# Projection pieces in place of unread products in the lead-in of a block-sparse attention

**Profile.** The page is one execution under the profiler, slowest core; times in us unless marked ns, Lnnn a source line. Parts: engine busy times, 40 slices in busy tenths (PEclk is TensorE's granted clock), DMA queues, the critical chain, the costliest instruction groups (busy, mean ns, idle before and its releaser), DMA issues.

```text
span 145.1 us, 3162 instructions; the slowest of 8 cores (143.6 to 145.1 us)
## 1 busy us (share of the span) xinstructions
PE 133.8 (92%) x1108; PEld 116.0 (80%) x1108; DVE 97.2 (67%) x343; ACT 85.0 (59%) x182; POOL 46.8 (32%) x79
## 2 busy tenths in 40 slices
PE   5987999999999999999999978999989898989982
PEld 4745998988999999999996667877787877768741
DVE  0577989896556677777554889768685969594032
ACT  4116787474526473236987766768676565647840
POOL 8451361683478902000545755041110110000000
PEclk9999999999999999999999999999999999999997
DMA  4799991000000000039590330300210000000002
GB/s 84 197 306 301 292 366 45 0 0 2 5 0 2 0 0 5 0 108 318 160 287 0 88 88 5 88 0 2 55 38 0 2 5 0 0 5 0 0 5 72
DMA packets 3683, 10.63 MB, mean 73 GB/s; under 512 B 682, under 2 KB 1460, under 8 KB 3284
## 3 DMA queue, kind: packets, MB, share of 16 engines
q1 hardware_dynamic: 3504, 10.41, 24.5%
q10 hardware_dynamic: 164, 0.02, 0.1%
HBM read 5.75 MB, written 0.26 MB: 41 GB/s over the span
## 4 chain that ended last, share of the span: by engine, by line
PE 61%; DVE 21%; DMA 4%; issue 4%; ACT 3%; POOL 3%; SPq 1%; DVEq 0%; ACTq 0%
PE banks L1049 59%; DVE junk L976 6%; DMA x_tok<-x_dram 4%; DVE actT L887 2%; POOL ln L612 1%; DVE stats L769 1%; DVE gt L816 1%; DVE zs L826 1%; DVE x_tok L872 1%; PE banks L1273 1%; POOL zl L639 1%; POOL qs L726 1%; DVE carry L834 1%; DVE moments L748 0%; DVE nm L986 0%
## 5 line engine op out<-in xcount | busy, mean ns | idle before, releaser
L976 DVE CUSTOM_DVE_ANT_0 junk<-banks,mask 128x384 f32<-128x384 f32 x64 | 31.7, 553 | 4.0 <-PE banks L1049 4.0
L531 ACT ACTIVATE sil<-banks,pack 128x384 f32<-128x384 f32 (+1 forms) x32 | 16.7, 527 | 21.6 <-PE banks L1049 21.5
L1049 PE MATMUL banks<-xh,W1s 128*128 128x384 f32 (+1 forms) x128 | 25.6, 321 | 0.3 <-DVE actT L887 0.2
L448 ACT ACTIVATE experts<-banks 128x512 f32<-128x512 f32 x32 | 18.3, 599 | 10.3 <-PE banks L1049 10.1
L887 DVE SCALAR_TENSOR_TENSOR actT<-banks,pack,sil 128x384 f32<-128x384 f32 (+1 forms) x32 | 17.3, 548 | 7.1 <-ACT sil L531 6.7
L1049 PEld LDWEIGHTS banks<-xh,W1s 128*128 128x128 f32 x128 | 19.5, 190 | 1.2 <-ACT xh L411 0.5
L1049 PE MATMUL banks<-experts,actT 128*128 128x128 f32 x160 | 20.4, 276 | 0.0
L1049 PEld LDWEIGHTS banks<-experts,actT 128*128 128x128 f32 x160 | 19.4, 191 | 0.2 <-issue 0.2
L1049 PE MATMUL banks<-xl,W1s 128*128 128x384 f32 (+1 forms) x64 | 14.7, 311 | 0.6 <-DVE xl L781 0.6
L872 DVE SCALAR_TENSOR_TENSOR x_tok<-banks,w,x_tok 128x128 f32<-128x128 f32 x40 | 11.8, 345 | 4.5 <-PE banks L1049 3.8
L616 POOL TENSOR_TENSOR W1s<-experts,W1s 128x512 fp32r<-128x512 f32 x7 | 9.1, 1305 | 13.9 <-ACT W1s L403 12.2
(11 more groups left out here) (222 smaller groups left out, 250.0 us busy)
## 6 DMA issues: line engine op xcount, KB each, us to landing
experts<-experts_dram SPq DMA_DIRECT2D x7, 384.0 KB, 12.2
W1s<-kz SPq DMA_DIRECT2D x1, 1536.0 KB, 7.0
W1s<-W1s SPq DMA_DIRECT2D x1, 1536.0 KB, 7.3
pack<-pack_dram SPq DMA_DIRECT2D x1, 1028.0 KB, 15.0
kz<-ks SPq DMA_DIRECT2D x8, 78.0 KB
W1s<-ks SPq DMA_DIRECT2D x8, 78.0 KB
pack<-pack_dram SPq DMA_DIRECT2D x1, 578.5 KB, 8.5
x_tok<-x_dram SPq DMA_DIRECT2D x1, 320.0 KB, 6.3
```

Source lines behind the costliest of these rows:

```text
L448: S.activation(pT[:, n % 8, :], bank[score_bank(n)[0]], ACT.Exp, bias=e_["otherm"] if PARTS[i // 2] == "other" else 0.0).then_inc(p_ready, 1)
L531: S.activation(sil[:, u % 2, 0:n], bank[2 * (u % 2)][:, 0:n], ACT.Silu, bias=b1[:, j, e:e + 1]).then_inc(sil_ready, 1)
L976: V.tensor_tensor_reduce(junk[:, 2 * (n % 2) + m, :].rearrange("p (k n) -> p k n", k=3), mine, mask1[:, tile, :].rearrange("p (k n) -> p k ...
L1049: return pe.matmul(o, l, r_, start=first, stop=last, **k)
```

**Timings so far.**

- time, median of 3 runs: 147.04 us (146.84 to 147.08)
- profiled execution: 146.87 us
- its span, slowest core (all cores): 145.1 us (143.6 to 145.1)
- PE busy: 133.8 us (92%), 1108 products
- DVE busy: 97.2 us (67%)
- ACT busy: 85.0 us (59%)
- POOL busy: 46.8 us (32%)
- chain that ended last: PE 61%, DVE 21%, DMA 4%, issue 4%
- mean granted TensorE clock of the cores: 0.993 to 1.000

**Reference program.**

```python
xn = _layernorm(x)
qkv = xn @ c_attn_w + c_attn_b              # 16 heads of 8 columns
k_str = every 4th key; fk = concat(k_str, the block's own 64 keys)
w = einsum("bhnqd,bhnkd->bhnqk", q, fk) * scale + mask
w = softmax(w)
x = x + (w @ fv) @ c_proj_w + c_proj_b + (fft(xn) @ w_freq -> ifft, real) + bias
```

**Modification.** Counted over the list of steps: the two unread products beside A step 2 and the two beside A step 3 of the first unit go. The pieces K(1,3) and K(0,3) change places, and K(2,3) moves from behind the first unit's M to ahead of its N. K(2,2) moves from ahead of the second unit's A step 2 to behind the first unit's S step 0. On DVE alone the first unit's M (the sum `qm`) goes ahead of A step 0 of the second unit. The banks of the steps are reassigned: K(2,3) stays in bank 7, K(2,2) moves from bank 7 to bank 6.

```diff
-BUSY, BESIDE = 4, (0, 0, 2, 2)
+BUSY = 4
...
-LEAD_MB = (6, 7, 6, 7, 4, 5, 6, 7, 4, 7, 4, 5, 6, 4, 6, 7, 7)
+LEAD_MB = (6, 7, 6, 7, 4, 5, 6, 7, 4, 7, 4, 6, 5, 4, 7, 6)
...
 def late_steps():
-    steps = [("K", 0, 2), ("K", 1, 2), ("A", 0, 0), ("A", 0, 1), ("V", 0, 1), ("A", 0, 2), ("K", 0, 3), ("A", 0, 3),
-             ("K", 1, 3), ("K", 2, 1), ("N", 0, 0), ("A", 1, 0), ("M", 0, 0), ("K", 2, 3), ("A", 1, 1), ("K", 2, 2)]
+    steps = [("K", 0, 2), ("K", 1, 2), ("A", 0, 0), ("A", 0, 1), ("V", 0, 1), ("A", 0, 2), ("K", 1, 3), ("A", 0, 3),
+             ("K", 0, 3), ("K", 2, 1), ("K", 2, 3), ("N", 0, 0), ("A", 1, 0), ("M", 0, 0), ("A", 1, 1)]
...
         steps += [("S", u, 0)]
+        steps += [("K", 2, 2)] * (u == 0)
         steps += [("A", u + 1, 3)] * more
...
+def sums_first(steps):
+
+    at = steps.index(("A", 1, 0))
+    assert steps[at + 1] == ("M", 0, 0)
+    return steps[:at] + [steps[at + 1], steps[at]] + steps[at + 2:]
...
         @block.vector
...
-            wk.run(layer1, GAP_STEPS + STEPS)
+            wk.run(layer1, GAP_STEPS + sums_first(STEPS))
...
         @block.tensor
...
-                    if n < len(BESIDE):
-                        busy(BESIDE[n], AB[n % 2][0])
```

**Outcome.** The edit cost 1.4% of the run time.

| | before | changed |
|---|---|---|
| time, median (lowest to highest) | 146.94 us (146.76 to 147.08), 4 runs | 149.19 us (148.40 to 149.46), 4 runs |
| ratio | | 1.014 (95% interval 1.009 to 1.019) |
| profiled execution | 146.87 us, span 145.1 | 148.40 us, span 146.6 |
| PE, DVE busy on the slowest core | 133.8, 97.2 us | 134.7, 97.2 us |
| mean granted clock of the cores | 0.993 to 1.000 | 0.964 to 1.000 |

The changed kernel is slower, by 1.4%. The ratio, and the counts and spans of cores in the table of experiments, leave out disturbed runs, in which one die's cores took longer at a lower clock (here that of 149.29 us), while the medians have them.

A forecast was written before the change was run, and what follows sets the result against it. VectorE's maxima set the pace where the change acts, TensorE from about 92 us. The second unit's maxima were to end 0.65 to 0.85 us earlier; taking 0.65, 147.04 - 0.65 = 146.4 us, likely between 145.9 and 147.1.

The forecast's parts named there:

- two waits of VectorE's: Before first unit's A steps 2 and 3, VectorE idles 0.41 and 0.44 us; removing both wins about 0.9 us with surrounding gaps.
- making the first sum ahead of the second unit's maxima: VectorE's 0.41 us sum put first: S steps start earlier, second unit's first maxima some 0.7 us later, partly lost anyway.
- What is won before it should stay won: From about 92 us TensorE is the limit; the change takes no read product out there, so earlier gains should remain.
- the new idle stretch of TensorE ahead of the second unit's third scores: Ahead of the second unit's A step 2, TensorE gets a new idle stretch of about 1 us.
- the way to the slower side: Unread products gone plus new idle stretch: TensorE's granted clock halves, giving 148.2 us; chance of any slower outcome 0.14.
- both of its causes: For TensorE's clock falling to half: the unread products gone, and a new idle stretch of about 1 us.
- The price of 1.8 us for one slice of 3.6 us at half clock: TensorE's granted clock falling from 1.00 to half for one 3.6 us slice costs about 1.8 us.

**Why the prediction was wrong, point by point.**

The measured outcome: the change took the kernel from 146.94 to 149.19 us; the forecast was 146.4, range 145.9 to 147.1. The main cause is TensorE's granted clock. It fell from 2.4 to 1.2 GHz on 18 of 24 core executions, against 0 of 304 for the kernel before; in the traced execution the falls began between 81.1 and 87.0 us. A core that fell had a mean span of 145.99 us, one that kept its clock 144.27, and the time is that of the slowest of eight. Two parts of the change open the door, each by itself. With only the unread products beside the first unit's scores left out of the kernel before, 19 of 48 fell, those of the traced execution at 81.1 to 83.2 us, and it took 148.13 us. With these products kept and the rest of the change made, 22 of 48 fell, those of the traced execution at 87.6 to 88.9 us, behind a new idle stretch of TensorE of 1.4 us, and it took 149.27 us. With the products kept and VectorE's sum in its old place the stretch was 0.20 us, none of 96 fell, and it took 146.75 us.

- **Right: leaving out the unread products ends two waits of VectorE's, about 0.9 us by the first unit's last maximum.** It was 1.03 us in the changed kernel, and 1.16 us at the second unit's sum when only they were left out.
- **Wrong: making the first sum ahead of the second unit's maxima delays the first of them by some 0.7 us, part of which would have been lost anyway, so the last of them still ends 0.65 to 0.85 us earlier.** This is the step that failed in the sum. VectorE waited 0.59 us for the sum's products, 0.42 us passed in the sum and 0.18 us behind it, 1.2 us in all ahead of the first maximum, and the last maximum was held up 0.26 us by the piece moved ahead of it. The maxima ended 0.49 us earlier only. The forecast gave the moved piece no cost. Counted to the second unit's sum, the earlier first sum cost 0.33 us with the piece in its old place, the moved piece nothing with the sum in its old place, and the two together 1.23 us (13.50, 13.17 and 14.40 us from the four unread products ahead of the first scores, against 13.19 in the kernel before).
- **Missed: what GpSimd does when its piece moves.** The piece projected behind the first scores of the other kind (step S) was joined at 89.95 to 90.67 us, just as VectorE wrote the second unit's addends; the first addend took 0.73 us in place of 0.17, which gave the last 0.49 us back. With the join made to wait, the addend took 0.17 us, and cores at full clock were 0.52 us shorter. The Trainium skill, page "SBUF — State Buffer", section "SBUF: two separate sides", says that VectorE, in its 2-port modes, shares a pair of ports with GpSimd, and that the instruction that starts first holds it to its end. The trace agrees: the addend started 0.03 us behind the join and ended 0.04 us behind it; in which mode it ran the trace does not show.
- **The sum without the clock** is thus zero: 1.16 us won by the products, 1.2 us lost by the moves, and spans of 144.27 us against 144.38 on cores that kept the clock. "What is won before it should stay won" was right: with only the products left out, cores at full clock were 1.03 us shorter (143.35 against 144.38). But in the changed kernel nothing was left to keep.
- **Undersized: the new idle stretch of TensorE ahead of the second unit's third scores.** It was forecast at about 1 us and measured 1.43.
- **Undervalued: the clock.** It stood in the forecast as the way to the slower side, at 148.2 us, with a chance of 0.14 for any slower outcome, and named by both of its causes. That chance was the worse error. The full clock in every stretch of the kernel before was read as room to spare; it was full because of the products that nothing reads. The price of 1.8 us for one slice of 3.6 us at half clock matches the mean of the fallen cores (145.99 against 144.27 is 1.7) by luck. In the traced execution, counted from the four unread products to a core's end, three cores with 3.4 us at half clock took 0.8, 0.9 and 1.3 us more than the cores at full clock (67.0 us), one with 6.8 us took 1.4 more, and one with 10.2 us (core 3, 81.1 to 91.4 us) took 2.5 more. A single slice was priced too high, and falls that last longer were not in the forecast. The Trainium skill, page "TensorE: Matmul & The Clock Gate", section "Why this matters for your kernels", warns of idle gaps between bursts of products above a certain length. The later falls came behind a gap of 1.4 us, shorter than that, and the early ones with no gap above 0.3 us in the 5 us before; the measurement decides.

That the early falls come from the work missing beside the first unit's scores is shown by taking it out alone. That the later ones need the idle stretch ahead of the second unit's third scores is shown twice: by filling it with unread products (no traced fall there, and 147.64 us with 30 of 80 fallen, a share like that of the early falls alone) and by closing it. What else they need is open, as length alone does not decide: the kernel that never fell with the sum in its old place has another idle stretch of 1.16 us about 3 us later. Why one core falls and its neighbour with the same program doesn't is open too. Keeping one unread product beside each step in place of two, with the sum in its old place, wasn't tried.

**What to carry to other kernels.**

Products that nothing reads may be what holds TensorE's clock. Before they are replaced, leave them out alone, read the granted clock of every core over several executions, and let the slowest core decide. Before an instruction is put first on an engine, add up what it waits for as well as what it takes, since all of it stands ahead of the work it overtakes. When two moves meet at one place, measure them together: here each alone cost 0.33 us or nothing, and both cost 1.23 us. When a piece of work is moved, follow it through every engine that handles it, to the last one: its copy or join can land on the instruction that matters.

**What the runs showed of the hardware that was not expected.**

- Four unread products of 512 columns in TensorE's idle stretch of 1.4 us cost nothing (second unit's sum at 13.17 us against 13.25, spans at full clock 144.30 against 144.27) and took 1.5 us off the time (149.19 to 147.64).
- With an idle stretch of 1.4 us ahead of the second unit's third scores, 22 of 48 core executions fell, with 0.65 us 8 of 48 (on another chip), with 0.20 us none of 96. Yet the kernel of these 96 was idle for 1.16 us some 3 us later, and the kernel before for 0.54, 0.40 and 0.73 us between 85 and 91 us, both without a fall. The fall can come more than a microsecond behind the stretch's end (with the products kept and the rest of the change made, on core 0: end at 87.68, fall at 88.9 us).
- Without any idle stretch above 0.3 us in the 5 us before, the clock fell at 81.1 to 84.1 us on some cores once two pairs of 512-column products were left out. Ahead of a fall at 81.1 us TensorE's recorded busy time was 2.77 of 3.00 us, as on the same core of the kernel before, which kept its clock.
- A VectorE instruction on 8 elements a partition took 0.72 to 0.73 us where GpSimd's join had just begun, 0.45 us where the join was 0.30 us old, and 0.17 us otherwise.
